# A two-step graph layer with top-p attention: batched normalisation, k and q moved on VectorE, maxima first, and a sorted search of 32 values

## The edit

- x is loaded and normalised in three batches of 4, 4 and 3 tiles instead of two of 4 and 7. The folding of the weights is split into two jobs, and each Newton step of the reciprocal square root takes three instructions instead of four.
- The first conversion of weights stands ahead of the k and q jobs. Two of the four ScalarE copies of each chunk of k and q become VectorE copies of what the other two wrote.
- In step 0 the maxima of all eleven tiles come first, with the "first" products between them; the "into" products, and the "feat" jobs, come behind the search of the first group.
- In step 1 the search on the captured values has one narrow round instead of three, which moves the upper bound alone and aims 16 instead of 8 values away. Instead of two windows of 8 sorted values it takes one of 32 (four sorts, with three replacements between them), and the steps that find the cut work on 32 values.
- One more "spread" product stands ahead of the first turned tile of step 1. The last normalisation works on tiles in batches of 6, 2, 2 and 1 instead of 4, 2, 2, 2 and 1, at later places of the list.

```diff
 EVALS = [4, 3]
-NARROW = [0, 3]
-WINDOWS = [1, 2]
+NARROW = [0, 1]
+SORTED = 32
 AIM = [4.0, 12.0]
-AIM_NEAR = 8.0
+AIM_NEAR = 16.0
...
     i = t - GROUPS[s][g][0]
-    return i, (g % 2) * WIDE + i, g
-
-
-LN_HALVES = [list(range(0, 4)), list(range(4, NT))]
-NORMS = [[0, 1, 2, 3], [4, 5], [6, 7], [8, 9], [10]]
+    return i, (t if s == 0 else (g % 2) * WIDE + i), g
+
+
+LN_BATCHES = [[0, 1, 2, 3], [4, 5, 6, 7], [8, 9, 10]]
+NORMS = [[0, 1, 2, 3, 4, 5], [6, 7], [8, 9], [10]]
...
@@ -91,7 +97,7 @@
     capture = [("capture", s, g)] if s == 1 else []
     return [("round", s, g, e) for e in range(EVALS[s])] + capture \
         + [("narrow", s, g, e) for e in range(NARROW[s])] \
-        + [("window", s, g, w) for w in range(WINDOWS[s])] + [("found", s, g)]
+        + [("window", s, g), ("found", s, g)]
...
     H = [("ht", t) for t in range(NT)]
-    yield from [("ln", 0), ("ln", 1), ("relu", 0), ("relu", 1), H[0], ("relu", 2), H[1], ("relu", 3), H[2], ("fold",)]
-    for t in range(4, 9):
-        yield from [("relu", t), H[t - 1]]
-    yield from [("qk", 0, 0), ("relu", 9), H[8], ("relu", 10), H[9], H[10], ("kq", 0, 0), ("qk", 0, 1), ("kq", 0, 1)]
-    yield from [("qk", 0, 2), ("kq", 0, 2), ("weights", 0)]
-
-    fill = list(halved([("into", t) for t in range(NT)] + [("first", t) for t in range(NT)]))
-    starts = [k for k, x in enumerate(fill) if x[0] == "first" or x[0] == "into" and x[2] == 0] + [len(fill)]
-
-    def J(a, e):
-        return fill[starts[a]:starts[e]]
-
+    U = [("relu", t) for t in range(NT)]
+    yield from [("ln", 0), U[0], U[1], ("ln", 1), H[0], U[2], H[1], U[3], H[2], ("fold", 0), U[4], H[3], ("ln", 2), U[5], H[4]]
+    yield from [("fold", 1), U[6], H[5], U[7], H[6], U[8], H[7], U[9], H[8], U[10], ("weights", 0), ("qk", 0, 0), H[9], H[10], ("kq", 0, 0)]
+    yield from [("qk", 0, 1), ("kq", 0, 1), ("qk", 0, 2), ("kq", 0, 2)]
+
+    V = [("first", t) for t in range(NT)]
     F = [("feat", t) for t in range(NT)]
-    yield from [L(0, 0), T(0, 0), L(0, 1), T(0, 1), F[0], E(0, 0)] + J(0, 1)
-    yield from [L(0, 2), T(0, 2), F[1], E(0, 1)] + J(1, 2)
-    yield from [L(0, 3), T(0, 3), F[2], E(0, 2)] + J(2, 3)
-    yield from [L(0, 4), T(0, 4), F[3], E(0, 3), ("weights", 1)] + J(3, 4)
-    yield from [L(0, 5), T(0, 5), F[4], E(0, 4)] + J(4, 5)
-    yield from [L(0, 6), T(0, 6), F[5], E(0, 5)] + J(5, 6)
-    yield from [L(0, 7), T(0, 7), F[6], E(0, 6)] + J(6, 7)
-    yield from [F[7], F[8], L(0, 8), E(0, 7)]
+    yield from [L(0, 0), T(0, 0)]
+    for t in range(1, NT):
+        yield from [L(0, t), T(0, t), E(0, t - 1), V[t - 1]]
+        if t == 8:
+            yield ("weights", 1)
+    yield E(0, NT - 1)
     yield ("guess", 0, 0)
-    yield from search(0, 0)
-    yield from J(7, 8)
-    yield from [F[9], F[10]]
-    yield from J(8, 17)
-    yield from [("trim", 0, 0), T(0, 8), ("trim", 0, 1), ("trim", 0, 2), ("trim", 0, 3)]
-    yield from J(17, 19)
-    yield E(0, 8)
-    yield from J(19, 22)
-    yield from kept_tile(0, 0, extra=[L(0, 9)])
-    yield from [T(0, 9), E(0, 9)]
+    finding = search(0, 0)
+    yield from [finding[0], V[NT - 1]]
+    yield from finding[1:]
+    for x in halved([("into", t) for t in range(NT)]):
+        if x[0] == "into" and x[2] == 0:
+            yield F[x[1]]
+        yield x
+    yield from trims(0)
+    yield from kept_tile(0, 0)
     yield ("guess", 0, 1)
     yield from search(0, 1)
     yield ("weights", 2)
-    yield from kept_tile(0, 1, 0, mid=[L(0, 10)])
-    yield T(0, 10)
+    yield from kept_tile(0, 1, 0)
     yield from trims(1)
     yield from kept_tile(0, 2, 1, 0)
     yield from kept_tile(0, 3, 2, 1)
-    yield E(0, 10)
     yield from kept_tile(0, 4, 3, 2)
     yield ("guess", 0, 2)
     yield from search(0, 2)
@@ -226,15 +221,15 @@
     yield from [finding[0], L(1, 4), T(1, 4)]
     yield from finding[1:]
...
-    for t in range(8):
+    for t in range(9):
         yield from [R[t], ("mix", t)]
     yield from K[0:2]
-    yield from kept_tile(1, 0, extra=[E(1, 4), R[8]])
-    yield ("mix", 8)
+    yield from kept_tile(1, 0, extra=[E(1, 4), R[9]])
+    yield ("mix", 9)
     yield from [K[2], L(1, 5), T(1, 5)]
-    yield from kept_tile(1, 1, extra=[E(1, 5), R[9]])
+    yield from kept_tile(1, 1, extra=[E(1, 5), R[10]])
     yield ("guess", 1, 1)
-    yield from [("mix", 9), R[10], ("mix", 10)]
+    yield ("mix", 10)
...
     yield from carry[6:]
-    yield from finding[4:7]
+    yield finding[4]
     yield from [E(1, 6), S[0], L(1, 8), E(1, 7), T(1, 8)]
-    yield from finding[7:9]
+    yield finding[5]
     yield E(1, 8)
     yield from attend_alone(1, 0)
     yield from [L(1, 9), T(1, 9)]
-    yield finding[9]
+    yield finding[6]
...
@@ -267,15 +262,14 @@
     yield from K[6:]
     yield ("norm", 0)
     yield from kept_tile(1, 6)
-    yield ("norm", 1)
     yield from kept_tile(1, 7, 6)
     yield from kept_tile(1, 8, 7)
+    yield ("norm", 1)
     yield from kept_tile(1, 9, 8)
+    yield from kept_tile(1, 10, 9)
     yield ("norm", 2)
-    yield from kept_tile(1, 10, 9)
+    yield from attend_alone(1, 10)
     yield ("norm", 3)
-    yield from attend_alone(1, 10)
-    yield ("norm", 4)
...
-        top8 = sb("top8", [P, WIDE, 8], FP32)
+        tops = sb("tops", [P, WIDE, SORTED], FP32)
+        top8 = tops[:, :, 0:8]
         small8 = sb("small8", [P, 3, WIDE, 8], FP32)
+        sums = sb("sums", [P, 2, WIDE, SORTED], FP32)
...
-        W_IN = [u11, u10, u21, u20]
-        U_DST = [ub16, ua16, ua16, ub16]
+        W_IN = [u10, u11, u21, u20]
+        U_DST = [ua16, ub16, ua16, ub16]
 
 
         @block.sync
         def _(sp):
-            m = LN_HALVES[1][0]
-            sp.dma_start(rhs[:, 0:m, :], x[0:m * P, :].rearrange("(t p) d -> p t d", p=P)).then_inc(x_loaded[0], 16)
+            def x_load(i, a, e):
+                sp.dma_start(rhs[:, a:e, :], x[a * P:e * P, :].rearrange("(t p) d -> p t d", p=P)).then_inc(x_loaded[i], 16)
+
+            x_load(0, 0, 4)
+            x_load(1, 4, 8)
             sp.dma_start(wst[:, :, 0:DA], w3.rearrange("(c p) n -> p c n", p=P)).then_inc(w_loaded, 16)
             sp.dma_start(wst[:, :, DA:P], w1.rearrange("(c p) n -> p c n", p=P)).then_inc(w_loaded, 16)
             sp.dma_start(w2sb[:, :], w2[:, :]).then_inc(w_loaded, 16)
-            sp.dma_start(rhs[:, m:NT - 1, :], x[m * P:(NT - 1) * P, :].rearrange("(t p) d -> p t d", p=P)).then_inc(x_loaded[1], 16)
+            x_load(2, 8, NT - 1)
             sp.wait_ge(x_padded, 1)
-            sp.dma_start(rhs[0:rows(NT - 1), NT - 1, :], x[(NT - 1) * P:N, :]).then_inc(x_loaded[1], 16)
+            sp.dma_start(rhs[0:rows(NT - 1), NT - 1, :], x[(NT - 1) * P:N, :]).then_inc(x_loaded[2], 16)
             sp.dma_start(ust[:, :, :], W_IN[0].rearrange("(c p) n -> p c n", p=P)).then_inc(u_loaded, 16)
...
                                          scale=k_scale).then_inc(k_hi, 1)
                     nc.scalar.activation(kq16[DA:P, 1, a:a + w], bank[n % BANKS][DA:P, 0:w], ACT.Copy,
                                          scale=k_scale).then_inc(k_hi, 1)
-                    nc.scalar.activation(kq16[DA:P, 0, a:a + w], bank[n % BANKS][0:DA, 0:w], ACT.Copy,
-                                         scale=k_scale).then_inc(kq_moved, 1)
-                    nc.scalar.activation(kq16[0:DA, 2, a:a + w], bank[n % BANKS][DA:P, 0:w], ACT.Copy,
-                                         scale=k_scale).then_inc(kq_moved, 1)
-                    act.wait_ge(kq_moved, 2 * (s * len(CHUNKS) + c + 1))
+                    act.wait_ge(k_hi, 2 * (s * len(CHUNKS) + c + 1))
                     nc.scalar.sem_inc(bank_read_scalar, 1)
...
                 for _ in range(3):
                     step(nc.vector.tensor_tensor(w, r, r, ALU.mult))
-                    step(nc.vector.tensor_tensor(w, w, y, ALU.mult))
-                    step(nc.vector.tensor_scalar(w, w, -0.5, 1.5, ALU.mult, ALU.add))
-                    step(nc.vector.tensor_tensor(r, r, w, ALU.mult))
+                    step(nc.vector.scalar_tensor_tensor(out=w, in0=w, scalar=-0.5, in1=y, op0=ALU.mult, op1=ALU.mult))
+                    step(nc.vector.scalar_tensor_tensor(out=r, in0=w, scalar=1.5, in1=r, op0=ALU.add, op1=ALU.mult))
...
-            def window(p, i, fence):
+            def window(p, i, fence, depth):
 
                 fence(below(p, high[:, 0, i:i + 1]))
-                fence(nc.vector.max(top8[:, i, :], work[:, :]))
-                fence(mass(p, top8[:, i, 7:8], tg[:, 1, i:i + 1]))
-
-            def upper_bound_moves(k, fence):
+                for j in range(0, depth, 8):
+                    fence(nc.vector.max(tops[:, i, j:j + 8], work[:, :]))
+                    if j + 8 < depth:
+                        fence(nc.vector.match_replace(out=work[:, :], in_to_replace=tops[:, i, j:j + 8],
+                                                      in_values=work[:, :], imm_value=0.0))
+                fence(mass(p, tops[:, i, depth - 1:depth], tg[:, 1, i:i + 1]))
+
```

(104 more changed lines are left out.)

## The program it belongs to

```python
def _adj_from_feats(Xa, W1, W2, W3):
    Q = Xa @ W1
    K = Xa @ W3
    logits = Q @ W2 @ K.T / TAU
    order = jnp.argsort(-logits, axis=1)
    vals = jnp.take_along_axis(logits, order, axis=1)
    probs = jax.nn.softmax(vals, axis=1)
    csum = jnp.cumsum(probs, axis=1)
    k_i = jnp.sum(csum < P_TOP, axis=1) + 1
    keep = jnp.arange(n)[None, :] < k_i[:, None]
    ...
    return jax.nn.softmax(masked, axis=1)
...
S = S + jnp.eye(n, dtype=X.dtype)
R = S / jnp.clip(S.sum(axis=1, keepdims=True), 1e-12)
Z = jnp.zeros_like(X)
Xf, Xa = (X, X)
for s in range(STEPS):
    A = _adj_from_feats(Xa, W1, W2, W3)
    Xf = R @ Xf
    Xa = A @ Xa
    Z = Z + (Xf @ U1s[s] + Xa @ U2s[s])
Y = X + Z
...
h = jnp.maximum(_layernorm(x, axis=-1), 0.0)
x = x + _L0_gnn_ref(h, adj, ...)
```

## The kernel as it stood

| | before |
|---|---|
| median of 3 runs | 653.99 us (653.44 to 654.76) |
| profiled execution, its own time | 653.99 us |
| span of its trace | 652.2 us |
| TensorE matmuls busy | 571.5 us (88%) |
| VectorE busy | 501.5 us (77%) |
| ScalarE busy | 265.2 us (41%) |
| GpSimd busy | 135.5 us (21%) |
| chain that ended last | VectorE 42%, TensorE 35%, ScalarE 9% |

### One profiled run, no edit

One profiled execution on the slowest core, in us unless ns is written; L12 is line 12 of the kernel. 1 busy time (PEld: TensorE's weight loads), 2 busy tenths in 40 slices (PEclk: granted clock), 3 DMA queues, 4 the chain that ended last, 5 costly groups with the idle time before them and its releaser, 6 DMA issues.

```text
span 652.2 us, 8485 instructions
## 1 busy us (share of the span) xinstructions
PE 571.5 (88%) x2705; PEld 275.8 (42%) x2705; DVE 501.5 (77%) x1889; ACT 265.2 (41%) x455; POOL 135.5 (21%) x95
## 2 busy tenths in 40 slices
PE   1468999979999979899999769999989999988980
PEld 1333344435455535434444335444445444444540
DVE  4748879678887445338999893994689999988995
ACT  2376972454555566372111125245643001023320
POOL 0003230000320584000243303100012211238020
PEclk9698999979999989799999969999999999998995
DMA  8002200000500431100000000001030000000021
GB/s 248 4 0 90 66 1 1 1 2 1 193 2 1 132 125 44 33 1 1 1 1 2 0 1 2 1 0 66 0 108 2 0 2 0 2 1 2 20 110 42
DMA packets 9522, 21.23 MB, mean 33 GB/s; under 512 B 1752, under 2 KB 1752, under 8 KB 9472
## 3 DMA queue, kind: packets, MB, share of 16 engines
q1 hardware_dynamic: 9472, 20.65, 9.4%
HBM read 17.88 MB, written 2.77 MB: 32 GB/s over the span
## 4 chain that ended last, share of the span: by engine, by line
DVE 42%; PE 35%; ACT 9%; issue 5%; DVEq 4%; DMA 2%; POOL 1%; SPq 0%; ACTq 0%; POOLq 0%
DVE work L885 11%; PE bank L1364 9%; PE bank L1365 9%; PE bank L1366 9%; DVE ust L1208 4%; DVEq L1276 4%; DVE work L890 3%; DMA rhs<-x 2%; PE lg L1434 1%; PE lg L1432 1%; DVE feat L1355 1%; DVE xT L1277 1%; PE turns L1497 1%; DVE small L1337 1%; DVE prob L1277 1%
## 5 line engine op out<-in xcount | busy, mean ns | idle before, releaser
L648 POOL TENSOR_TENSOR feat<-feat,copy 128x512 f32<-128x512 f32 x22 | 32.4, 1474 | 173.7 <-ACTq L685 173.7
L683 ACT ACTIVATE copy<-bank,rinv 128x512 f32<-128x512 f32 x22 | 15.1, 688 | 117.6 <-PE bank L1366 117.6
L1364 PE MATMUL bank<-feat,attT 128*128 128x512 f16 (+3 forms) x121 | 46.9, 387 | 0.0
L1365 PE MATMUL bank<-feat,attT 128*128 128x512 f16 (+3 forms) x121 | 46.8, 387 | 0.0
L1366 PE MATMUL bank<-feat,attT 128*128 128x512 f16 (+3 forms) x121 | 46.6, 385 | 0.0
L1364 PE MATMUL bank<-rhs,adj 128*128 128x512 f16 (+3 forms) x121 | 46.6, 385 | 0.0
L1364 PE MATMUL bank<-rhs,attT 128*128 128x512 f16 (+3 forms) x121 | 46.4, 383 | 0.0
L1365 PE MATMUL bank<-rhs,adj 128*128 128x512 f16 (+3 forms) x121 | 46.3, 383 | 0.0
L1366 PE MATMUL bank<-rhs,adj 128*128 128x512 f16 (+3 forms) x121 | 46.3, 383 | 0.0
L1365 PE MATMUL bank<-rhs,attT 128*128 128x512 f16 (+3 forms) x121 | 46.3, 383 | 0.0
L1366 PE MATMUL bank<-rhs,attT 128*128 128x512 f16 (+3 forms) x121 | 46.2, 382 | 0.0
(11 more groups left out here) (296 smaller groups left out, 1316.9 us busy)
## 6 DMA issues: line engine op xcount, KB each, us to landing
prob<-adj_t SPq DMA_DIRECT2D x10, 677.0 KB, 5.2
ust<-u SPq DMA_DIRECT2D x4, 1024.0 KB, 5.4
out<-feat SPq DMA_DIRECT2D x10, 256.0 KB
rhs<-x SPq DMA_DIRECT2D x1, 1536.0 KB
rhs<-x SPq DMA_DIRECT2D x1, 1024.0 KB, 5.4
ua<-x SPq DMA_DIRECT2D x4, 256.0 KB, 3.2
kq<-x SPq DMA_DIRECT2D x4, 256.0 KB, 4.6
prob<-x SPq DMA_DIRECT2D x2, 256.0 KB, 4.2
```

What stands on the lines that cost most here:

```text
L648: nc.gpsimd.tensor_tensor(out=feat[:, t, :], in0=feat[:, t, :], in1=copy32[:, n % RING, :], op=ALU.add).then_inc(split, 1)
L1364: nc.tensor.matmul(dst, l_hi, r_hi, start=first, stop=False)
L1365: nc.tensor.matmul(dst, l_hi, r_lo, start=False, stop=False)
```

## A guess before measuring

The prediction took the matrix engine to bound most of the kernel (matmuls busy 88% of the span), with VectorE taking over at the end. Terms 16 (opening and step 0) + 10 (step 1) + 10 (end) = 36 us gave 618 us, between 604 and 636.

## Measured

Faster: a run takes 3.2% less time than it did.

The changed kernel takes 633.79 us (median of 4 runs, 629.9 to 634.75) against 653.85 us: the ratio is 0.968, with a 95% interval of 0.964 to 0.972. That is 20 us less, where 36 were forecast. The profiled execution has a span of 632.7 us.

What follows compares the result with a forecast made beforehand.

Steps and rivals of the forecast that it cites:

- this term: Step 1: shorter search takes 6 of the 9.9 us wait, the ninth spread fills the rest: 10 us.
- The step that failed: Step 0: first turned tile 13 us earlier, end of step 0 some 16 us earlier.
- The opening: Three batches, fewer ScalarE copies and earlier weight conversion: first maxima, at 51.79 us, come about 11 us earlier.
- The new order itself: Step 0: maxima pacing gives a little back; groups' searches no longer hold up its end, some 16 us earlier.
- The end: After step 1's opening wait: last search and norms together bring 10 us, before the matmuls bound the norms.
- the norms: Last normalisation, on VectorE from 608.30 us on: loses about 6 us before the matmuls bound it.
- The last search: End of the kernel: the last search loses about 4 us.
- The other side: Searches: 32 sorted values miss some row's cut, whole-row loop runs, about 675 us; slower had chance 0.05.

## Looking back

### Why the direction and the range held, and the size did not

**The main cause of the gain.** Of the 19.5 us between the two traces 10.8 lie in step 1, between the row sums and the start of the last search. There TensorE stood still for 9.9 us before, until the first rows of step 1 were kept; the granted clock in the two stretches of 20 us around it was 0.89 and 0.85, so some of that time went at 1.2 GHz behind the standstill. In the changed kernel there is no such wait, and the granted clock in the same stage is 1.00 (2.4 GHz). Two things took the wait away: the new search (one narrow round and 32 sorted values) and one more spread product ahead of the first turned tile. Put alone into the kernel before, the two brought 15.3 us (654.7 to 639.4); the search by itself brought 12.0 us and left 2.3 of the wait, the spread by itself 6.4 and left 2.7. The forecast of 10 us for this term came out at 10.8: the stretch from the narrow round to the closing fell from 22.3 to 14.0 us, where 16 was the estimate. That estimate was scaled from four passes in 2.39 us, one of which was itself held up beside GpSimd: it took 1.40 us, the three others 0.40 each.

**The step that failed.** The forecast had the first turned tile of step 0 come 13 us earlier and the end of step 0 some 16. Measured were 1.0 us later and 3.3 us earlier. One cost was put at nothing, and two gains were taken too large.

- *The feat jobs beside the search, 7.9 us.* The change moves eleven GpSimd subtractions of 1.2 us beside the first search. The forecast gave them no price; GpSimd is busy for only 21% of the span. But a VectorE instruction that reads two operands from SBUF stood still until the GpSimd operation beside it ended, 0.99 us instead of 0.16 for a comparison of four values. The search took 34.5 instead of 27.8 us. TensorE then waited 4.7 us for its first kept rows, ran the eleven matmuls behind them in 2.61 us at a granted clock of 0.50, and waited 3.1 us for the copies after those. With nothing but these jobs (a ScalarE copy and a GpSimd subtraction each) put back between the maxima the search took 25.2 us, the first wait was gone, the eleven matmuls took 1.37 us at a clock of 1.00, the second wait was 0.9 us, and the kernel took 625.9 instead of 633.8 us.
- *The opening, 9.3 us instead of 11.* The wait for the folded weights did go from 8.8 to 0.5 us, and the first maxima came 9.3 us earlier. With the old order of step 0 behind the new opening the first search started 7.8 us earlier and the row sums came 9.3 us earlier, so this gain was passed on.
- *The new order itself, at most about 2 us instead of some 5.* The forecast added a few us because the groups' searches would no longer hold up step 0. But with all eleven maxima first, the first search starts at 91.2 us (86.5 before) although the maxima begin 9.3 us earlier: three more tiles of them, at 4.4 us each, stand ahead of it. With the feat jobs put back between the maxima the row sums came at 250.5 us, with the old order and the new opening at 252.2 us. That is 1.7 us, but the row sums of four traces with one and the same opening and step 0 lie up to 1.6 us apart (261.5 to 263.1), and in the whole time the two kernels were not told apart (625.9 and 625.0 us).

In sum 9.3 + 1.7 - 7.7 = 3.3 us at the row sums (7.7 is 258.2 - 250.5), where 16 were forecast.

**The end.** Forecast were 10 us, measured 5.4. The tail behind the last matmul went from 18.3 to 13.4 us, 4.9 of the 6 that were expected of the norms; where the old norms were kept (new search and spread alone in the kernel before) it stayed at 18.3 us. The last search lost 3.6 us, where about 4 were forecast. But 3.1 us came back between the end of that search and the last matmul. VectorE stands idle ahead of the first trim there, for 3.75 us instead of 1.49. The trace puts this down to no wait ("issue" in the chain that ended last). It comes with the new search: 3.75 to 3.96 us in all five kernels that have it, 1.49 in all three that have the old one. Why was not tried.

In the three other runs that have the new search and the old order of step 0 the last search took 82.0 us, 7.8 less than before, with the same instructions that took 86.2 here. The difference is again GpSimd, of which eleven or twelve operations run beside this search in each of these kernels. In the changed kernel 10 VectorE instructions of the search are over 0.3 us longer than the shortest of their kind and shape, with 10.2 us of extra time (11 and 10.4 us before); in the three runs it is 6, with 5.8 us. All of them overlap a GpSimd operation. Which instruction an operation meets depends on the moment: the second of these operations begins 9.8 us into the search in the changed kernel, and 10.4 us into it in the three runs. Nothing in the change aims at this. It fits that the new search was worth 9.0 us in the kernel before with the spread (648.4 to 639.4), and only 4.5 in the changed kernel (638.3 with the old search put back, against 633.8).

**The other side** did not come: the loop over whole rows, which would have run if 32 sorted values had not held some row's cut, has no instruction in the trace.

### What to carry to other kernels

When jobs are moved in a list, look at what the moved ones will stand beside: a GpSimd operation that is free beside sorts can cost nearly its whole length beside a chain of small VectorE instructions with two SBUF operands. In the trace this shows as single instructions many times longer than others of their line, which end together with a GpSimd operation. And two remedies for one wait are not added up: each is priced against what the other leaves. What a search costs is best read from several kernels: here the same one took 82.0 or 86.2 us, by what it happened to meet.

### What the runs showed of the hardware

A VectorE instruction of 0.16 us becomes one of about 1 us when it meets a GpSimd operation, for most of the length of which it does nothing. In the changed kernel all 30 VectorE instructions that are over 0.3 us longer than the shortest of their line and shape overlap a GpSimd operation; their extra time is 31.8 us in all. Sorts and replacements are spared: 46 MAX8 and 18 MATCH_REPLACE8 began at least 0.25 us ahead of the end of a running GpSimd operation, and none was over 0.2 us longer than the shortest of its line. The Trainium skill, page "SBUF — State Buffer", section "Who interferes with whom", says that a VectorE instruction with two SBUF inputs contends with a GpSimd instruction that reads SBUF, and that the order of issue decides which of the two blocks the other; the trace agrees, with the 0.16 us that become 0.99. It also says that a VectorE instruction with at most one SBUF input, outside the two-port modes, does not contend; the spared sorts agree. One SBUF input alone is no safe sign, though: a VectorE copy of 128x4 took 1.15 instead of 0.17 us in the first search of before, and a tensor_scalar of 128x4 0.97 instead of 0.17 us in that of the kernel with the feat jobs put back, each ending within 0.05 us of a GpSimd subtraction. A short VectorE chain beside a row of GpSimd operations thus meets nearly every one of them: 11 of 11 here.
